# Mean and mean square of a layer norm as two 64-column matmuls side by side, behind the attention block

### Which function is being tuned?

```python
x = x + 0.5 * ffn(layernorm(x))          # r = sigmoid(xr Wr'); out = r * (relu(xk Wk')^2 Wv')
x = x + attn(layernorm(x))
x = x + 0.5 * ffn(layernorm(x))

def attn(x):                              # 16 heads of 64
    q, k, v = x Wq', x Wk', x Wv'
    a = sigmoid(x Wg')
    h_t = a_t * h_(t-1) + k_t v_t'        # a state per head
    y_t = q_t h_t
    return layernorm(y) Wo'
# layernorm(z) = (z - mean) / sqrt(mean(z^2) - mean^2 + 1e-5), over the 1024 channels
```

### What does the change do?

Behind the block, one PSUM bank takes both statistics: a matmul with 64 columns of -1/1024 writes the mean to partitions 0 to 63, one with 64 columns of +1/1024 writes the mean square to partitions 64 to 127 (`tile_position` (0, 0) and (0, 64)). The unit ahead of Q is gone. ScalarE now copies the mean twice, once to each half of `nm`, squares it on 64 partitions, and writes `rs` twice by exponentials; its order in such a step is decays, V evacuation, mean, G evacuation, y evacuation. The FFN phases keep their own two full matmuls.

```diff
-        mean, sq = ([("mean", N)], [("squares", N)]) if ln else ([], [])
-        for key in mean + [("Q", N), ("K", N)] + sq + ([("G", N + 1)] if N + 1 < NN else []) + extras(N):
+        stats = [("stats", N)] if ln else []
+        for key in [("Q", N), ("K", N)] + stats + ([("G", N + 1)] if N + 1 < NN else []) + extras(N):
...
+            def both_means(of, i, N):
+
+                p = abank("stats", N)
                 if of == "y":
                     e.wait_ge(v_ya, 5 * (i + 1))
+                    e.wait_ge(v_yq, 5 * (i + 1))
                 else:
                     e.wait_ge(v_xs, 4 * xsums(i))
                     e.wait_ge(v_xq, 3 * xsums(i))
-                mm(p[:, :], allpos[:], (yq if of == "y" else xsq)[:, 0:TW], start=True, stop=True).then_inc(t_sq, 1)
+                mm(p[0:64, :], allneg[:, 0:64], (ya if of == "y" else xs)[:, 0:TW], start=True, stop=True,
+                   tile_position=(0, 0))
+                mm(p[64:128, :], allpos[:, 0:64], (yq if of == "y" else xsq)[:, 0:TW], start=True, stop=True,
+                   tile_position=(0, 64)).then_inc(t_stat, 1)
...
-                if ln:
-                    mean_of_sums(*ln, N)
                 proj("Q", N, "wq", t_q)
                 proj("K", N, "wk", t_kk)
                 if N >= 1:
                     block_of(N)
                 if ln:
-                    mean_of_squares(*ln, N)
+                    both_means(*ln, N)
                 if N + 1 < NN:
                     proj("G", N + 1, "wg", t_g)
...
+            def halves_mean(L, s_before, before, p):
+
+                e.wait_ge(s_before, before)
+                e.wait_ge(t_stat, L + 1)
+                for h in range(2):
+                    e.copy(nm[64 * h:64 * h + 64, :], p[0:64, :]).then_inc(a_nm, 1)
+                e.activation(msqs[64:128, :], p[0:64, :], AF.Square).then_inc(a_sq, 1)
+
+            def halves_rstd(L, s_before, before):
+                e.wait_ge(v_var, L + 1)
+                e.activation(msqs[64:128, :], msqs[64:128, :], AF.Ln, bias=epsb128[64:128]).then_inc(a_ln, 1)
+                e.wait_ge(a_ln, L + 1)
+                e.wait_ge(s_before, before)
+                for h in range(2):
+                    e.activation(rs[64 * h:64 * h + 64, :], msqs[64:128, :], AF.Exp, scale=-0.5).then_inc(a_rs, 1)
...
                 decays(N)
-                if ln:
-                    sums_square(p)
                 if N >= 1 and extras(N - 1) and extras(N - 1)[1][0] == "V":
                     v_evac(extras(N - 1)[1][1])
+                if ln:
+                    p = PB[AU["stats", N] % 4]
...
+                        halves_mean(L, v_cen, 4 * (A0 + a + 1), p)
+                    g_evac(N + 1)
                 if N >= 3:
                     y_evac(N - 3)
-                if N + 1 < NN:
+                if not ln and N + 1 < NN:
                     g_evac(N + 1)
...
+            def var_of_halves(L, p):
+                e.wait_ge(a_sq, L + 1)
+                e.tensor_tensor(msqs[64:128, :], p[64:128, :], msqs[64:128, :], ALU.subtract).then_inc(v_var, 1)
```

More of the change, by code:

```diff
@@ L107, in evacuations @@
 def evacuations(n):
-    return sum(AU_KEY[k][0] not in ("mean", "squares") for k in range(n % 4, n + 1, 4))
+    return sum(AU_KEY[k][0] != "stats" for k in range(n % 4, n + 1, 4))
 def kind(L):
@@ L115, in kind @@
         return "rows"
+    if lx(A0 + 1) <= L <= ly(NG - 2):
+        return "halves"
     return "matmul" if L in (lx(0), lx(1), lx(F2 + 1), ly(NG - 1)) else "sums"
 def row_ops(L):
-    return 8 if kind(L) == "rows" else 1
+    return {"rows": 8, "halves": 2}.get(kind(L), 1)
 def rows_done(L):
@@ L514, in ystats, with mean_of_sums, mean_of_squares @@
                 stats(ly(a), yraw[a % 2], ysq, None, 0, v_ysq, 0)
[L516 to L521, removed]
+            def mean_of_sums(i):
+                e.wait_ge(a_rs, rows_done(lx(i) - 1))
+                e.wait_ge(v_xs, 4 * xsums(i))
+                mm(PL[:, :], allneg[:], xs[:, 0:TW], start=True, stop=True).then_inc(t_stat, 1)
+            def mean_of_squares(i):
+                e.wait_ge(a_nm, rows_done(lx(i)))
+                e.wait_ge(a_sq, lx(i) + 1)
+                e.wait_ge(v_xq, 3 * xsums(i))
+                mm(PL[:, :], allpos[:], xsq[:, 0:TW], start=True, stop=True).then_inc(t_sq, 1)
+            def both_means(of, i, N):
+                p = abank("stats", N)
                 if of == "y":
                     e.wait_ge(v_ya, 5 * (i + 1))
+                    e.wait_ge(v_yq, 5 * (i + 1))
                 else:
                     e.wait_ge(v_xs, 4 * xsums(i))
[L526 to L537, removed]
                     e.wait_ge(v_xq, 3 * xsums(i))
-                mm(p[:, :], allpos[:], (yq if of == "y" else xsq)[:, 0:TW], start=True, stop=True).then_inc(t_sq, 1)
+                mm(p[0:64, :], allneg[:, 0:64], (ya if of == "y" else xs)[:, 0:TW], start=True, stop=True,
+                   tile_position=(0, 0))
+                mm(p[64:128, :], allpos[:, 0:64], (yq if of == "y" else xsq)[:, 0:TW], start=True, stop=True,
+                   tile_position=(0, 64)).then_inc(t_stat, 1)
             def bcast_mean(L):
@@ L554, in bank_free @@
                 key, N = AU_KEY[n]
-                if key in ("mean", "squares"):
+                if key == "stats":
                     of, i = norm_at(N)
-                    L = (ly if of == "y" else lx)(i)
-                    e.wait_ge(a_sq if key == "mean" else v_var, L + 1)
+                    e.wait_ge(v_var, (ly if of == "y" else lx)(i) + 1)
                 else:
@@ L637, in ffn @@
                 if nxt and i != 1:
-                    mean_of_sums("x", i + 1)
+                    mean_of_sums(i + 1)
                 for m in range(NJ):
@@ L641, in ffn @@
                     if nxt and i != 1 and m == (5 if i in (2, F2 + 1) else 1):
-                        mean_of_squares("x", i + 1)
+                        mean_of_squares(i + 1)
                 for m in range(NJ):
@@ L1050, in y_evac @@
                     elif j == 0 and a > 0:
-                        e.wait_ge(t_sq, by_sums(ly(a - 1)))
+                        e.wait_ge(t_stat, ly(a - 1) + 1)
                     e.activation(bct(yq[:, tile(j if j < 4 else 2 + j % 2)]), y, AF.Square)
@@ L1080, in scalar @@
                     L = (ly if ln[0] == "y" else lx)(ln[1])
[L1081 to L1087, removed]
                 decays(N)
-                if ln:
-                    sums_square(p)
                 if N >= 1 and extras(N - 1) and extras(N - 1)[1][0] == "V":
                     v_evac(extras(N - 1)[1][1])
+                if ln:
+                    p = PB[AU["stats", N] % 4]
+                    if ln[0] == "y":
+                        halves_mean(L, v_cen, 4 * (A0 + a + 2), p)
+                    elif a >= 2:
+                        halves_mean(L, v_yc, 4 * (a - 1), p)
+                    else:
+                        halves_mean(L, v_cen, 4 * (A0 + a + 1), p)
+                    g_evac(N + 1)
                 if N >= 3:
                     y_evac(N - 3)
-                if N + 1 < NN:
+                if not ln and N + 1 < NN:
                     g_evac(N + 1)
                 if ln and ln[0] == "y":
-                    sums_rstd(L, v_app, 4 * (A0 + a + 2))
+                    halves_rstd(L, v_app, 4 * (A0 + a + 2))
                 elif ln and a >= 2:
-                    sums_rstd(L, v_yn, 4 * (a - 1))
+                    halves_rstd(L, v_yn, 4 * (a - 1))
                 elif ln:
-                    sums_rstd(L, v_app, 4 * (A0 + a + 1))
+                    halves_rstd(L, v_app, 4 * (A0 + a + 1))
                 if extras(N) and extras(N)[0][0] == "V":
@@ L1142, in var, with var_of_sums @@
                 e.tensor_tensor(msq[:, :], PL[64:128, 0:HW], msq[:, :], ALU.subtract).then_inc(v_var, 1)
-            def var_of_sums(L, p=PL):
+            def var_of_sums(L):
                 e.wait_ge(t_sq, by_sums(L))
                 e.wait_ge(a_sq, L + 1)
-                e.tensor_tensor(msqs[:], p[:, :], msqs[:], ALU.subtract).then_inc(v_var, 1)
+                e.tensor_tensor(msqs[:], PL[:, :], msqs[:], ALU.subtract).then_inc(v_var, 1)
+            def var_of_halves(L, p):
+                e.wait_ge(a_sq, L + 1)
+                e.tensor_tensor(msqs[64:128, :], p[64:128, :], msqs[64:128, :], ALU.subtract).then_inc(v_var, 1)
             def x_sum(i, n):
@@ L1584, in vector @@
                 if ln:
-                    var_of_sums((ly if ln[0] == "y" else lx)(ln[1]), PB[AU["squares", N] % 4])
+                    var_of_halves((ly if ln[0] == "y" else lx)(ln[1]), PB[AU["stats", N] % 4])
                 if j == 3 and a >= 1:
```

### What does the profiler show before the change?

The page is one execution under the profiler, slowest core; times in us unless marked ns, Lnnn a source line. Parts: engine busy times, 40 slices in busy tenths (PEclk is TensorE's granted clock), DMA queues, the critical chain, the costliest instruction groups (busy, mean ns, idle before and its releaser), DMA issues.

```text
span 2618.3 us, 58043 instructions; the slowest of 8 cores (2614.7 to 2618.3 us)
## 1 busy us (share of the span) xinstructions
PE 2578.9 (98%) x19750; PEld 1193.8 (46%) x19750; DVE 2116.4 (81%) x3524; ACT 1333.8 (51%) x2640; POOL 218.0 (8%) x365
## 2 busy tenths in 40 slices
PE   6999999999999999999999999999999999999999
PEld 2444444444444444444444444444444444444444
DVE  4888888888678788888888888878888888888885
ACT  4444444444466666565666656566552444444441
POOL 1000000000001111111111111111110000000000
PEclk9999999999999999999999999999999999999999
DMA  9766896676433333334334433433474545445442
GB/s 146 175 132 157 185 205 133 159 160 143 128 70 72 79 81 88 87 89 93 75 80 79 88 89 87 94 75 78 94 209 129 141 114 132 134 109 145 104 139 97
DMA packets 218480, 305.79 MB, mean 117 GB/s; under 512 B 77904, under 2 KB 127056, under 8 KB 217168
## 3 DMA queue, kind: packets, MB, share of 16 engines
q0 software_dynamic: 79632, 134.26, 26.6%
q1 hardware_dynamic: 138560, 167.81, 22.9%
HBM read 243.32 MB, written 109.05 MB: 135 GB/s over the span
## 4 chain that ended last, share of the span: by engine, by line
PE 95%; DVE 2%; issue 1%; ACT 1%; DMA 1%; DVEq 0%; POOL 0%; ACTq 0%; POOLq 0%
PE P L482 95%; DMA s_W_wkf<-wkf 1%; DVE s_xk L1208 0%; DVE s_lam L1375 0%; DVE s_tr L1228 0%; ACT s_kr L938 0%; DVE s_xr L1212 0%; ACT s_em L1014 0%; ACT s_nm L903 0%; DVE s_xres L1239 0%; ACT s_rs L912 0%; DVE s_st L1423 0%; DVE s_kact L1218 0%; DVE s_xs L1159 0%; ACT s_la L1028 0%
## 5 line engine op out<-in xcount | busy, mean ns | idle before, releaser
L482 PE MATMUL P<-s_xk,s_W_wkf 128*128 128x512 bf16 x2048 | 457.1, 382 | 7.1 <-DMA s_W_wkf<-wkf 6.9
L482 PE MATMUL P<-s_kact,s_W_wvf 128*128 128x512 bf16 x2048 | 447.4, 379 | 2.4 <-DVE s_tr L1228 2.3
L482 PE MATMUL P<-s_xr,s_W_wr 128*128 128x512 bf16 x2048 | 448.6, 379 | 0.6 <-DVE s_xr L1212 0.6
L482 PEld LDWEIGHTS P<-s_xk,s_W_wkf 128*128 128x128 bf16 x2048 | 201.1, 98 | 247.3 <-issue 14.3
L482 PEld LDWEIGHTS P<-s_kact,s_W_wvf 128*128 128x128 bf16 x2048 | 200.2, 98 | 244.0 <-issue 3.5
L482 PEld LDWEIGHTS P<-s_xr,s_W_wr 128*128 128x128 bf16 x2048 | 200.1, 98 | 241.8 <-issue 1.8
L1228 DVE SCALAR_TENSOR_TENSOR s_tr<-P,s_s 128x512 bf16<-128x512 f32 x256 | 167.5, 685 | 123.8 <-PE P L482 122.3
L938 ACT ACTIVATE s_kr<-P 128x512 bf16<-128x512 f32 x256 | 149.2, 594 | 232.4 <-PE P L482 138.1
L945 ACT ACTIVATE s_s<-P 128x512 bf16<-128x512 f32 x256 | 148.5, 598 | 196.2 <-PE P L482 195.7
L482 PE MATMUL P<-s_xn,s_W_wg 128*128 128x512 bf16 x1024 | 242.6, 380 | 1.1 <-ACT s_msqs L921 0.8
L482 PE MATMUL P<-s_xn,s_W_wk 128*128 128x512 bf16 x1024 | 241.9, 379 | 0.0
(11 more groups left out here) (130 smaller groups left out, 3306.9 us busy)
## 6 DMA issues: line engine op xcount, KB each, us to landing
s_xres<-x SPq DMA_DIRECT2D x64, 1024.0 KB, 7.9
s_xb<-x POOLq DMA_DIRECT2D x96, 512.0 KB, 8.2
x<-s_xres SPq DMA_DIRECT2D x32, 1024.0 KB, 6.8
s_xa<-x POOLq DMA_DIRECT2D x128, 256.0 KB, 3.7
x<-s_xa POOLq DMA_DIRECT2D x128, 256.0 KB, 2.6
o<-s_xres SPq DMA_DIRECT2D x30, 1024.0 KB, 5.1
s_W_wkf<-wkf POOLq DMA_DIRECT2D x1, 2048.0 KB, 23.4
s_W_wr<-wr POOLq DMA_DIRECT2D x1, 2048.0 KB, 34.8
```

The lines of the kernel that those rows point to most:

```text
L482: return e.matmul(*args, skip_group_check=True, **kw)
```

### How fast was the old version?

| | |
|---|---|
| time, median of 3 runs | 2621.5 us (2620.86 to 2621.51) |
| profiled execution, slowest core | span 2618.3 us (8 cores: 2614.7 to 2618.3) |
| TensorE (PE) busy | 2578.9 us, 98% of the span |
| chain that ended last | PE 95% |
| VectorE (DVE) busy | 2116.4 us, 81% |
| ScalarE (ACT) busy | 1333.8 us, 51% |
| granted TensorE clock | 0.999 on every core |

### What did the forecast say?

The prediction took TensorE to bound the kernel in the attention phase. Saving 0.20 to 0.22 us in 31 places, 6.2 to 6.8 us, with no new TensorE wait, gave 2615.0 us, range 2611.5 to 2619.5 us.

### What happened to the run time?

The edit cost 0.58% of the run time.

The changed kernel takes 2636.1 us (median) against 2621.0 us: slower, ratio 1.0058, 95% interval 1.0045 to 1.0072. The profiled execution spans 2634.4 us on the slowest core, 2630.3 to 2634.4 us over the eight, at a clock of 0.998 to 0.999, as before.

The account below looks back on a forecast made before the run.

Parts of the forecast that it names:

- TensorE bounds the kernel: Attention phase: TensorE is busy 99.95 of 100 us in fixed order, so time follows what it no longer streams.
- No new wait of TensorE is expected: Attention norms: y evacuation slips some 3 us, but the next block reading that bank is at 1258.2 us.
- the mean, G's evacuation, the variance, the normalisation and the y evacuation: Behind the block: mean at about 1251.4 us, G's evacuation by 1251.53, variance 1251.79, normalisation 1256.58, y evacuation some 3 later.
- the exponentials of one step: On ScalarE: they end near 1256.2 us, just before VectorE takes up the normalisation at 1256.58 us.
- About 1.8 us a norm: Added on ScalarE: second copy of 0.6 us, second exponential of 0.6 us, and the mean moved behind the block.
- The way to the other side: Late y evacuation, V evacuations and decays delay the next block 0.4 us in 31 places, 12 us; slower's chance 0.06.
- The pair costs about what one matmul costs now: Statistics on TensorE: both stream together, perhaps 0.02 us more for the second load; gain 0.20 to 0.22 us in 31 places.

### Why the time rose, and what the prediction missed

The main cause of the measured outcome is a wait that the change made new. In 15 of the 16 attention groups the block of the `j` = 2 step (64 small matmuls of the recurrence) waits for ScalarE's copy of the group's fourth V tile out of PSUM: 1.07 us each time (median) and 16.2 us in total in the trace after, where the whole time rose by 15 us. With that copy alone moved ahead of the decays, and everything else of the change in place, the kernel took 2619.0 us instead of 2636.1 us, and none of these 15 waits was left.

- "TensorE bounds the kernel": this was read rightly. It was busy all but 0.05 of 100 us, in a fixed order. It also means that any new wait of TensorE adds in full.
- "No new wait of TensorE is expected": this step failed. The prediction followed the mean, G's evacuation, the variance, the normalisation and the y evacuation to those who wait for them, and these came out much as it said: G's evacuation started 3.22 us behind the block's start where 3.07 us had been, and VectorE waited 0.20 us for the exponentials of one step, which, counted from the block, ended 0.6 us later than forecast. It did not follow the end of ScalarE's queue, the V copy behind the decays of the next step, to the block that reads it. That copy had 1.47 us of room: it ended 1.69 us ahead of the block, and a block that waits starts 0.22 us behind it.
- "About 1.8 us a norm" more on ScalarE behind the block: the term was too small. It has the mean, a second copy and a second exponential, but not the square, which moved along with the mean: 2.4 us of passes. Counted from the block in front (medians), the copy ended at 7.98 us before and at 10.75 us after, 2.77 us later, while the next block itself was due 0.24 us later. The net shift is 2.53 us: 1.06 us over the room, and the step grew by 1.07 us over the same step without the wait. Even the 1.8 us of the prediction were more than the room.
- No part of it does it alone. With only the second copy and the second exponential added to the kernel before, it took 2621.6 us, level with before, and the copy came 0.91 us later. With both statistics moved behind the block as full matmuls, and single passes, the net shift was 1.66 us, the wait 0.17 us in 15 groups (median), and the time 2623.9 us in one execution. The two shifts add up to 2.57 us, about the 2.53 us of the whole change. A rise that comes only when two additions together pass a threshold isn't found by costing them one by one; the room has to be written down first.
- The way to the other side that the prediction named was of this kind, V evacuations and decays making the next block wait, and it gave 2627 us. It had 0.4 us in 31 places where 1.07 us in 15 were measured, and a chance of 0.06, which was too low: no room had been read for it. The blocks behind the 15 norms of `y` did not wait.
- "The pair costs about what one matmul costs now", a gain of 6.2 to 6.8 us: the first half was right in kind, the two matmuls start 0.01 us apart. The term was still mis-sized, and there was no gain. By the distance from block to block a norm costs 0.46 us before (0.21 us for the mean in one step, 0.25 us for the squares in the next, over 9.41 us) and 0.49 us with the pair. So with the wait gone the kernel was level with before (0.9994, interval 0.9983 to 1.0004). Two full matmuls one after the other in the pair's place cost 0.48 us, so in the whole the pair saved nothing against them. Two things took the gain back. G's weight load does not run ahead under the pair: 0.37 us from load to load, against 0.13 us behind a full matmul; with one full matmul in the pair's place (and the mean square left out) the step was 0.13 us shorter and the time 3.5 us, near the 31 x 0.13 = 4.0 us. And the first statistics matmul behind the block comes later: its load starts 0.80 us behind the block's first in the changed kernel, in the one with the copy moved and in the one with a single full matmul, and 0.69 us in the kernel before. The full matmul in that place costs 0.36 us over a plain step, not 0.25 us.
- The Trainium skill says in "TensorEngine Tiling (Array Packing)", Key Properties, that a change of the tiling mode drains the TensorE, while different tiles load and multiply in parallel. The trace agrees with both in kind: the pair overlaps, and the load of the full-width G behind it starts 0.33 us after the pair's second load, where behind a full matmul it starts 0.13 us after that matmul's load. No run here tells a drain from another reason for the late load.

### What carries over to other kernels?

Where one engine is bound and in order, the work of the others is free only up to the room of each thing that they hand to it. Before work is added or moved on such an engine, list every release on its queue up to the next idle stretch, with the room of each, and compare the whole shift with the smallest. If the shift is larger, look for an order first: here moving one copy ahead of the decays gave back 17 us.
A matmul in another tile shape between full ones is not priced by its columns alone: count also the weight load of the next one, if the trace shows that it doesn't run ahead.

### What did the runs show of the hardware?

- ScalarE takes as long for 64 partitions as for 128: 0.59 us for a copy of 64x512 and 0.586 us for one of 128x512. Writing a result to both halves costs a full second pass.
- Behind the block of 64 small matmuls the number of waits ahead of the next matmul shows. Median from the block's first load to the next unit's first: 0.67 us for G, with one wait; 0.69 us for a statistics matmul with two (the squares in the kernel before, and the mean in the kernel with two full matmuls behind the block); 0.80 us with three (the pair, and the one full matmul in its place). That the third wait is the reason is inferred from these four kernels; no run changed the waits alone.
- Two 64-column matmuls over all 128 rows, in two column groups, start 0.01 us apart and are done in about the time of one, but the next full weight load starts 0.37 us behind their first load and not 0.13 us.
